# Waits of the last gathers: a filled-tile count from a table in place of a constant

**Profile.** One profiled execution on the slowest core, in us unless ns is written; L12 is line 12 of the kernel. 1 busy time (PEld: TensorE's weight loads), 2 busy tenths in 40 slices (PEclk: granted clock), 3 DMA queues, 4 the chain that ended last, 5 costly groups with the idle time before them and its releaser, 6 DMA issues.

```text
span 3633.5 us, 76990 instructions
## 1 busy us (share of the span) xinstructions
PE 3511.1 (97%) x24448; PEld 3197.5 (88%) x24448; DVE 2446.9 (67%) x5024; ACT 2164.6 (60%) x5225; POOL 1495.3 (41%) x1943
## 2 busy tenths in 40 slices
PE   6999998999999999999999999999999999989995
PEld 4667775899999999999999999999999999978995
DVE  5667673676777777767777776676777767766555
ACT  5889995455555565555556555555655555545773
POOL 5779896322222242222234222223422222365555
PEclk8999999999999999999999999999999999999998
DMA  9970000211001210100012001001210010126887
GB/s 358 362 253 1 37 1 18 83 29 35 29 29 38 74 54 29 34 30 29 29 49 87 29 29 35 29 29 37 92 36 29 29 35 29 53 91 242 286 278 251
DMA packets 99003, 302.01 MB, mean 83 GB/s; under 512 B 12064, under 2 KB 12064, under 8 KB 98080
## 3 DMA queue, kind: packets, MB, share of 16 engines
q1 hardware_dynamic: 93728, 283.29, 23.2%
q0 software_dynamic: 5120, 16.78, 1.4%
HBM read 233.97 MB, written 100.14 MB: 92 GB/s over the span
## 4 chain that ended last, share of the span: by engine, by line
PE 91%; POOL 3%; DVE 2%; ACT 2%; issue 2%; DMA 1%; another core or an unknown queue 0%; SPq 0%; POOLq 0%; DVEq 0%; ACTq 0%
PE ps L1122 65%; PE ps L1470 10%; PE ps L1204 2%; PE ps L1244 2%; PE ps L1225 2%; PE ps L1245 2%; PE ps L1581 1%; PE ps L1239 1%; ACT arena_r L1783 1%; POOL arena_r L890 1%; PE ps L1596 1%; PE ps L1379 1%; PE ps L1725 1%; PE ps L1258 1%; DVE arena_f L2276 1%
## 5 line engine op out<-in xcount | busy, mean ns | idle before, releaser
L1122 PE MATMUL ps<-arena_r 128*128 128x256 f32 (+3 forms) x17364 | 2685.7, 307 | 7.2 <-DVE arena_r L2196 3.3
L1122 PEld LDWEIGHTS ps<-arena_r 128*128 128x128 f32 (+1 forms) x17364 | 2357.0, 188 | 147.6 <-issue 8.5
L2196 DVE TENSOR_TENSOR arena_r<-ps,arena_r 128x512 fp32r<-128x512 f32 (+4 forms) x1512 | 789.2, 531 | 496.4 <-ACT arena_r L1783 494.8
L1783 ACT ACTIVATE arena_r<-ps 128x512 fp32r<-128x512 f32 (+5 forms) x1588 | 724.8, 475 | 627.0 <-PE ps L1470 348.5
L2244 DVE CUSTOM_DVE_ANT_0 arena_f<-ps,arena_f 128x801 f32<-128x801 f32 (+1 forms) x512 | 523.1, 1022 | 132.1 <-PE ps L1122 106.1
L860 POOL CAST arena_r<-arena_f 128x512 fp32r<-128x512 f32 x194 | 119.8, 618 | 1044.8 <-PE ps L1122 885.5
L1470 PE MATMUL ps<-arena_f 128*128 128x128 f32 (+1 forms) x3328 | 501.5, 273 | 7.1 <-DVE arena_r L2196 5.4
L1929 ACT ACTIVATE arena_f<-arena_f 128x1601 f32<-128x1601 f32 x256 | 417.3, 1631 | 114.2 <-DVE arena_f L2248 113.6
L1783 ACT ACTIVATE arena_r<-arena_f 128x512 fp32r<-128x512 f32 (+1 forms) x741 | 383.5, 540 | 47.2 <-DVE arena_f L2790 39.8
L1470 PEld LDWEIGHTS ps<-arena_f 128*128 128x128 f32 (+1 forms) x3328 | 384.7, 140 | 10.4 <-DVE arena_r L2196 6.8
L2276 DVE TENSOR_REDUCE arena_f<-ps 128x1 f32<-128x800 f32 (+1 forms) x256 | 252.2, 991 | 142.5 <-PE ps L1204 138.8
(11 more groups left out here) (194 smaller groups left out, 3088.2 us busy)
## 6 DMA issues: line engine op xcount, KB each, us to landing
xs_d<-arena_f SPq DMA_DIRECT2D x33, 1024.0 KB, 13.8
arena_f<-in_wq SPq DMA_DIRECT2D x66, 512.0 KB, 3.6
arena_f<-in_wo SPq DMA_DIRECT2D x64, 512.0 KB, 3.6
spare<-in_ctx_t SPq DMA_DIRECT2D x32, 800.5 KB, 8.8
arena_f<-in_wg SPq DMA_DIRECT2D x32, 512.0 KB, 5.1
arena_f<-in_wd SPq DMA_DIRECT2D x32, 512.0 KB, 3.8
arena_f<-in_wu SPq DMA_DIRECT2D x31, 512.0 KB, 6.0
arena_f<-xs_d SPq DMA_DIRECT2D x31, 512.0 KB, 4.4
```

The costliest lines, as they stand in the source:

```text
L1122: ins = pe.matmul(dst, left[a], right[c], start=start and n == 0, stop=stop and n == len(parts) - 1)
L1783: return act.activation(dst, src, ACT.Copy, **kw)
L2196: return dve.tensor_tensor(dst, src, raw(hi), ALU.subtract)
```

**Old kernel.**

| | before |
|---|---|
| median of 3 runs | 3628.24 us (3627.89 to 3634.49) |
| profiled execution, its own time | 3635.22 us |
| span of the profile | 3633.5 us |
| busy: PE / DVE / ACT / POOL | 3511.1 / 2446.9 / 2164.6 / 1495.3 us |
| chain that ended last | PE 91%, POOL 3%, DVE 2%, ACT 2% |

**Computes.**

```python
def _L1_ffn_ref(hidden_states, gate_w, bias, Wg, Wu, Wd, Sg, Su, Sd):
    ...
    scores = jax.nn.sigmoid(x @ gate_w.T) + bias
    topk_w, topk_idx = jax.lax.top_k(scores, TOPK)      # TOPK = 4, E = 16
    topk_w = topk_w / (jnp.sum(topk_w, axis=-1, keepdims=True) + 1e-20)
    cw = jnp.sum(jax.nn.one_hot(topk_idx, E, dtype=x.dtype) * topk_w[..., None], axis=1)
    g = jnp.einsum('th,eih->eti', x, Wg)
    u = jnp.einsum('th,eih->eti', x, Wu)
    z = jax.nn.silu(g) * u
    zw = z * cw.T[:, :, None]
    out = jnp.einsum('eti,ehi->th', zw, Wd)
    out = out + jax.nn.silu(x @ Sg.T) * (x @ Su.T) @ Sd.T
    return out.reshape(orig_shape)
...
x = x + _L1_ffn_ref(_layernorm(x, axis=-1), ...)
return x
```

**Change tried.** VectorE counts, from the table of the last tile of each expert, how many tiles experts 0 to 12, 13, 14 and 15 filled, even and odd tiles apart, and writes eight semaphore values to `stored`; it does so in the third turn of the tile loop. Before each k, GpSimd reads two of them into registers (`value_load`) and waits on the two store semaphores with these in place of constants. `wait_alone` waits for the pairs that it is given and then counts up a semaphore of the engine's own. The 31 tiles are computed and stored as before.

```diff
+        stored = little(2 * TOPK)
...
             for k in range(TOPK):
+                if k == 0:
+                    pool.wait_ge(dve_tab, 3)
+                tiles_in = [pool.value_load(stored[0:1, 2 * k + i:2 * k + i + 1].bitcast(I32), min_val=CTX0 + 16,
+                                            max_val=CTX0 + 16 * ((tiles_of_experts(E1 - TOPK + k + 1) + 1 - i) // 2))
+                            for i in range(2)]
                 for i in range(2):
-                    pool.wait_ge(dma_ys[i], CTX0 + 16 * ((tiles_of_experts(E1 - TOPK + k + 1) + 1 - i) // 2))
+                    wait_alone(pool, (dma_ys[i], tiles_in[i]))
                 for t in range(TOK):
...
+            def tiles_until():
+
+                filled = strided(pick_k, 0, (TILES, TOPK), (1, TILES))
+                dve.wait_ge(dve_sum, 2)
+                link(B, dve.tensor_tensor(filled, strided(tile_num, 0, (0, TOPK), (1, TILES)),
+                                          strided(end_e, E1 - TOPK, (1, TOPK), (0, TILES)), ALU.is_lt))
+                for i in range(2):
+                    link(B, dve.tensor_reduce(strided(picked[:, 0, 0], i, (2, TOPK)),
+                                              strided(pick_k[:, 0, 0], i, (TILES, TOPK), (2, (TILES + 1 - i) // 2)),
+                                              AX_X, ALU.add))
+                link(B, dve.tensor_scalar(picked[:, 0, 0, 0:2 * TOPK], picked[:, 0, 0, 0:2 * TOPK], 16.0, float(CTX0),
+                                          ALU.mult, ALU.add))
+                dve.tensor_copy(stored.bitcast(I32), picked[:, 0, 0, 0:2 * TOPK]).then_inc(dve_tab, 1)
...
             for j in range(TILES):
                 product_tile(j, 0)
+                if j == 2:
+                    tiles_until()
                 if j + 1 < TILES:
                     rows_low(j + 1)
                 z_low_tile(j, 0)
```

**Forecast.** It took GpSimd's gathers to bound the kernel's end: 10.36 us of waiting removed, less 5 for table reads and 0.3 for counting, about 5 us net, giving 3623.0 us, range 3617.5 to 3628.5.

**Effect.** Change in run time: -0.32%.

The changed kernel took 3618.83 us (median of 6 runs, 3616.39 to 3624.02) beside 3629.21 us before (6 runs, 3627.89 to 3638.66). The ratio is 0.9968, 95% interval 0.9958 to 0.9978: 0.32% faster, some 11.6 us (0.0032 times 3629.21), at least 0.22%; the medians lie 10.4 us apart. The time lies in the range, 1.3 us above its low end; the likeliest class, "within 0.2%", was missed.

A forecast was written before the change was run, and what follows sets the result against it.

The forecast's parts named there:

- within 0.2%: Whole kernel: the time stays the same to within 0.2%, chance 0.64, beside 0.31 faster and 0.05 slower.
- the gathers on GpSimd set the end: Kernel end: GpSimd's 32 gathers, issued from 3582.84 to 3625.52 us, set the time; about 8 us follow.
- the wait ahead of them goes: Before the first gather: GpSimd's 10.36 us idle for the store of the 28th tile goes.
- the gain is capped near 10 us: Kernel end: gain at most 10.36 us; gather seventeen needs VectorE's first sum, possible only after its tile work ends at 3592.35 us.
- eight table reads on GpSimd give back 5 us: In GpSimd's row of gathers: eight reads at 0.80 us, 6.4 us, part hidden, taken as 5 us lost.
- the counting costs 0.3 us on the path: Counting on VectorE: five small operations, about 1.2 us, mostly hidden in slack; 0.3 us taken as lost.
- a net of 5 us: Whole kernel: gain of about 5 us, from 10.36 less 5 for reads less 0.3 for counting.

**Why the prediction was right about the wait and wrong about the price of the reads.**

The main cause of the result: before, GpSimd stood idle 10.36 us between its last weight split and its first gather, waiting for a 28th tile that the routing (22 to 24 tiles) never fills; after, 0.15 us. The time from that split to the end of the span fell from 61.0 to 50.1 us, and the kernel takes 0.9968 (0.9958 to 0.9978) of the time before. With the same instructions but the old counts in the table, the kernel took 1.0007 of the time before and the idle time was 10.88 us again; with the true counts as plain constants and no table, it took 0.9966.

That the time of 3618.83 us still lies in the range (3617.5 to 3628.5) is owed to the range's width: its low end is about the sum with nothing given back, 3628.24 less 10.36, or 3617.9 us.

- That the gathers on GpSimd set the end, and that the wait ahead of them goes: right. 10.2 us of idle time went. Of the 10.9 us by which the tail shortened, the rest is a row of gathers 0.96 us shorter, less 0.25 us at the landing, both within the scatter between executions: with constants in the waits the row took 42.75 us, as before.
- That the gain is capped near 10 us because VectorE's first sum can start only after its tile work: right; the interval of the gain, some 8 to 15 us, takes in 10.36. After, the first sum starts at 3586.29 us and gather 17, which needs it, at 3587.50; in the run with constants gather 17 waited 0.64 us for it. A still earlier start would bring next to nothing more.
- That eight table reads on GpSimd give back 5 us: this is the step that failed. It put the reads into the row of gathers at 0.80 us each, the time between two issues of SyncE with one such read between them, with part hidden. They do cost 0.55 us each on GpSimd's sequencer, but the sequencer runs ahead of the engine: the first read started 3.6 us before the first gather, and no gather shows a gap above 0.31 us. Even with forty reads in place of eight, the first gather was 3.20 us late and the others 0.2 together. With the eight, the first gather came 0.15 us after the last split, and with constants and no reads at all 0.14 us: the term of 5 us is nothing that the traces can tell from zero.
- That the counting costs 0.3 us on the path: too high by that much. It took VectorE 3 us, more than twice the estimate of 1.2, and all of it in slack: from the tile beside the counting to the last one TensorE took 252.90 us with it and without it.
- So a net of 5 us should have been 10, the time at the low end of the range was the likely one, and "within 0.2%" should have been the less likely class.

That a read is no work for the engine could have been reasoned: the page "Perfetto Trace Analysis" of the Trainium skill (Sequencer Loop) says that the sequencer pushes an engine's instructions into a queue and starts control instructions itself. By that rule the trace agrees: the reads stand on the sequencer at 3568.3 us while gathers run on the engine, 8.6 us ahead of gather 9 that waits on them.

The page "DMA: Bandwidth & Descriptors" of the Trainium skill (Latency and other measured facts) puts the floor of a `tensor_load` at about 600 ns. Here the load itself took 0.29 us and a whole read 0.55; the measurement decides.

One more reading: the wait that went was hiding a second. With the filled count used for the first eight gathers alone, the ninth waited 7.15 us for the 29th tile and the kernel took 0.9988 of the time before (0.9979 to 0.9998). Behind the second lies a third: with all four counts from the table gather 17 started at 3587.50 us, and the 30th tile landed only near 3593.0, so the old count there would have cost some 5.5 us (an estimate; no run tests it). The change needed the table at three of its four places at least.

**What to carry to other kernels.**

A wait for the worst case costs time only where nothing else holds the engine at that moment: find the idle time that it ends, then ask which gate comes next, here the second wait, then the third, and then the first sum on VectorE. A value read from a table costs the engine only what its sequencer cannot do ahead of it: here ten reads behind gathers that were already queued delayed the next one by 0.2 us at most, two ahead of the first gather by nothing that shows, and ten there by 3.20 us. Undo the number and keep the instructions (the maxima through the table) to tell the effect of a wait from that of the build around it.

**What the runs showed of the hardware.**

GpSimd's sequencer ran several gathers ahead of its engine: ten reads of 0.55 us each, begun while the third gather ran, delayed the ninth by 0.02 us. VectorE's small operations, each of which waits for the last, were dearer in the third turn than in the routing: 0.65 us for a 128x8 operation and 1.22 for a 128x8 conversion, against 0.18 us for 128x31 ones in the routing of the kernel before:

```profile
3287.30 0.18 DVE L2722 TENSOR_SCALAR spare<-spare 128x31 f32<-128x31 f32 x1
...
3287.72 0.18 DVE L2724 CAST spare<-spare 128x31 int32<-128x31 f32 x1
```

In the third turn GpSimd was at four splits all that while (3318.92 to 3324.03 us), and beside these routing operations it only issued scatters; whether that is the reason no run tests.
